# Embedding tower: a fourth block of tables read by one-hot matmuls, ids broadcast by DMA, inner groups paired, two tables split on GpSimd

### What is the reference?

```python
e = jnp.stack([tbl_0[ids[:, 0]], tbl_1[ids[:, 1]], ..., tbl_38[ids[:, 38]]], axis=1)   # 512 x 39 x 32
p, q = e[:, ROW, :], e[:, COL, :]                                                      # all pairs i < j
z = jnp.einsum('bpc,apc,bpa->bp', p, w, q)                                             # 512 x 741
h = jnp.concatenate([z, dense_ctx], axis=1)
h = jnp.maximum(h @ W_top1 + b_top1, 0.0)
h = jnp.maximum(h @ W_top2 + b_top2, 0.0)
y = h @ W_top3
```

### What does the change do?

`HOT` goes from 3 to 4: sixteen tables are read by one-hot matmuls (36 slices in place of 26, since the fourth block has ten), and six blocks are gathered (92 indirect DMAs in place of 108). The ids of the one-hot blocks are stored as int16 and come to all 128 partitions by four DMAs of ScalarE's queue, each reading one source into every partition; the matmuls and copies that spread them, and the conversion to fp16, go. A table is no longer rounded: its first bf16 part is the upper half of each float, read with a stride, and two subtractions make the other parts. VectorE does them for tables 0 and 1; GpSimd does them for tables 2 and 3, ahead of its first gather. The pairs inside two neighbouring blocks form one group of two chunks with two tiles each; each tile there is made by four 32x32 matmuls. The ring of one-hot buffers has six places in place of seven, and every gathered block is transposed two groups ahead.

```diff
-HOT = 3
+HOT = 4
-OHBUF = 7
+OHBUF = 6
+SPLIT_BY_POOL = (2, 3)
+WITHIN = [({0: None, 1: 0, 2: 0, 3: 1}, {0: 3, 1: 2, 2: 3, 3: None}),
+          ({0: 1, 1: 3, 2: 1, 3: 0}, {0: 2, 1: None, 2: None, 3: 2})]
+def within(n):
+    tiles = []
+    for met in WITHIN[n % 2]:
+        met = {q: (r if r is not None and max(q, r) < size(n) else None) for q, r in met.items()}
+        tiles.append((n, n, None, D, met))
+    return tiles
+def cell(n, tile, q):
+    r = WITHIN[n % 2][tile][q]
+    return q if r is None else r
...
-            low, high = {1: 0, 2: 0, 3: 1}, {0: 3, 1: 2, 2: 3}
-            groups.append([[(n, n, 0, 2 * D, low), (n, n, 2 * D, 2 * D, high)]])
...
+        if n % 2:
+            groups.append([within(n - 1), within(n)])
...
-AHEAD = {n: (0 if n < 5 else 2) for n in range(NBLK)}
+AHEAD = {n: 2 for n in range(NBLK)}
...
+    out = [("onehot", 0), ("onehot", 1), ("split", 0)]
+    made = 2
     for s in range(NSLICE):
         while made < min(NSLICE, s + OHBUF - 1):
+            if made in FIRST_SLICE:
+                out.append(("split", FIRST_SLICE.index(made)))
             out.append(("onehot", made))
...
+        parts_of = [(halves(table[h])[1], halves(rest[h])[1], halves(rest[h])[0]) for h in range(HOT)]
...
+        def split(engine, queue, h):
+            queue.wait_ge(table_in[h], 16)
+            engine.tensor_tensor(rest[h][:], table[h][:], parts_of[h][0], ALU.subtract).then_inc(table_rest[h], 1)
+            queue.wait_ge(table_rest[h], 1)
+            engine.tensor_tensor(parts_of[h][2], rest[h][:], parts_of[h][1], ALU.subtract).then_inc(table_low[h], 1)
...
         def _(pool):
             nc.gpsimd.memset(e_blk[P - D:P, NBLK - 1, :], 0.0).then_inc(pad_zeroed, 1)
+            for h in SPLIT_BY_POOL:
+                if h == SPLIT_BY_POOL[0]:
+                    pool.wait_ge(pad_zeroed, 1)
+                split(nc.gpsimd, pool, h)
+                pool.wait_ge(table_low[h], 1)
             pool.wait_ge(ids_in, 16)
...
         def _(act):
-            act.dma_start(hot_raw[:], hot_ids).then_inc(hot_in, 16)
             act.dma_start(row_of[:], hot_rows).then_inc(row_of_in, 16)
+            for h in range(HOT):
+                every = bass.AP(hot_ids.tensor, hot_ids.offset + h * Q * B, [[0, P], [1, Q * B]])
+                act.dma_start(hot_ids_16[:, h * Q * B:(h + 1) * Q * B], every).then_inc(hot_in[h], 16)
...
-                            last = nc.tensor.matmul(t_ps[:, T_AT[k] + at, :], w[row:row + rows, slot(n, m), :],
-                                                    e_blk[row:row + rows, n, :], start=True, stop=True)
+                            if m < n:
+                                last = nc.tensor.matmul(t_ps[:, T_AT[k] + at, :], w[row:row + rows, slot(n, m), :],
+                                                        e_blk[row:row + rows, n, :], start=True, stop=True)
+                            else:
+                                for q in range(Q):
+                                    r = cell(n, at, q)
+                                    last = nc.tensor.matmul(t_ps[D * q:D * q + D, T_AT[k] + at, :],
+                                                            w[D * r:D * r + D, slot(n, m), D * q:D * q + D],
+                                                            e_blk[D * r:D * r + D, n, :], start=True, stop=True)
```

More of the change, by code:

```diff
@@ L53, in plan @@
     for n in range(NBLK):
-        if size(n) == Q:
-            for m in range(n):
+        for m in range(n):
+            if size(n) == Q:
                 groups.append([[full(n, m, 0), full(n, m, 1)], [full(n, m, 2), full(n, m, 3)]])
-            low, high = {1: 0, 2: 0, 3: 1}, {0: 3, 1: 2, 2: 3}
-            groups.append([[(n, n, 0, 2 * D, low), (n, n, 2 * D, 2 * D, high)]])
-        else:
-            for m in range(n):
+            else:
                 groups.append([[full(n, m, r) for r in range(size(n))]])
-            low, high = {1: 0, 2: 0}, {1: 2}
-            groups.append([[(n, n, 0, 2 * D, low), (n, n, 2 * D, 2 * D, high)]])
+        if n % 2:
+            groups.append([within(n - 1), within(n)])
     return groups
@@ L122, in last_group @@
 def last_group(n):
-    return max(g for g in range(NG) if GROUPS[g][0][0][0] == n)
+    return max(g for g in range(NG) if GROUPS[g][0][0][0] == n and GROUPS[g][0][0][1] != n)
 def transpose_at(n):
-    if n == HOT:
-        return 0
     return last_group(n - 1) + 1 - AHEAD[n]
-AHEAD = {n: (0 if n < 5 else 2) for n in range(NBLK)}
+AHEAD = {n: 2 for n in range(NBLK)}
 DENSE_AT = 10
 def steps():
[L139 to L145, removed]
+    out = [("onehot", 0), ("onehot", 1), ("split", 0)]
+    made = 2
     for s in range(NSLICE):
         while made < min(NSLICE, s + OHBUF - 1):
+            if made in FIRST_SLICE:
+                out.append(("split", FIRST_SLICE.index(made)))
             out.append(("onehot", made))
@@ L150, in steps @@
         out.append(("slice", s))
-        out += early.get(s, [])
         if s == DENSE_AT:
@@ L180, with tower @@
 NORMAL_BLOCKS = NBLK - HOT
-def tower(nc, dense_t, ids_t, tables, hot_ids, hot_tables, hot_rows, which_c, w_all, w1_z, w1_dense, b1_t, w2_t, b2_t,
+def tower(nc, dense_t, ids_t, tables, hot_ids, hot_tables, hot_rows, w_all, w1_z, w1_dense, b1_t, w2_t, b2_t,
           w3_t, ident_c, select_c, out):
@@ L186, in tower @@
     bf16 = mybir.dt.bfloat16
-    fp16 = mybir.dt.float16
+    int16 = mybir.dt.int16
     int32 = mybir.dt.int32
@@ L215, in tower @@
         select = sb("select", [P, 2 * D - Q])
-        hot_raw = sb("hot_raw", [Q * HOT, B], int32)
-        hot_16 = sb("hot_16", [Q * HOT, B], fp16)
-        which = sb("which", [Q * HOT, Q * HOT, P], fp16)
         row_of = sb("row_of", [P, NSLICE])
@@ L223, in early_sb @@
                 return early.enter_context(nc.sbuf_tensor(name, shape, dt))
-            hot_ids_16 = early_sb("hot_ids_16", [P, Q * HOT * B], fp16)
+            hot_ids_16 = early_sb("hot_ids_16", [P, Q * HOT * B], int16)
             table = [early_sb(f"table{h}", [P, Q, JS[h], D]) for h in range(HOT)]
-            table_parts = [early_sb(f"table_parts{h}", [P, 3, Q, JS[h], D], bf16) for h in range(HOT)]
+            rest = [early_sb(f"rest{h}", [P, Q, JS[h], D]) for h in range(HOT)]
             onehot = early_sb("onehot", [P, OHBUF, Q * B], bf16)
@@ L241, in tower, with halves @@
         y_ps = z_ps[:, 0:P]
-        hot_ps = [z_ps[:], spare[:], z_ps[:]]
+        hot_ps = [z_ps[:], spare[:], z_ps[:], spare[:]]
+        def halves(tile):
+            two = tile[:].bitcast(bf16).rearrange("p q j (d s) -> p q j d s", s=2)
+            return two[:, :, :, :, 0], two[:, :, :, :, 1]
+        parts_of = [(halves(table[h])[1], halves(rest[h])[1], halves(rest[h])[0]) for h in range(HOT)]
         dense_ps = [t_ps[:, m, :] for m in range(H1 // P)]
         ids_in = sem("ids_in")
-        hot_in = sem("hot_in")
+        hot_in = [sem(f"hot_in{h}") for h in range(HOT)]
         row_of_in = sem("row_of_in")
@@ L254, in tower @@
         pad_zeroed = sem("pad_zeroed")
[L255 to L261, removed]
+        table_rest = [sem(f"table_rest{h}") for h in range(HOT)]
+        table_low = [sem(f"table_low{h}") for h in range(HOT)]
         onehot_ready = sem("onehot_ready")
@@ L324, in _ @@
             sp.dma_start(ids[:], ids_t).then_inc(ids_in, 16)
-            sp.dma_start(which[:], which_c).then_inc(hot_in, 16)
             for h in range(HOT):
@@ L357, in _ @@
             for step in STEPS:
[L358 to L374, removed]
+                if step[0] == "picked":
                     h = step[1]
@@ L417, in _ @@
             for step in STEPS:
[L418 to L424, removed]
+                if step[0] == "onehot":
                     s = step[1]
                     h, j = SLICES[s]
+                    if s == 0:
+                        dve.wait_ge(row_of_in, 16)
                     if j == 0:
-                        dve.wait_ge(ids_ready, Q // 2 * (h + 1))
+                        dve.wait_ge(hot_in[h], 16)
                     if s >= OHBUF:
@@ L434, in _ @@
                                             row_of[:, s:s + 1], None, ALU.is_equal).then_inc(onehot_ready, 1)
[L435 to L446, removed]
+                elif step[0] == "split" and step[1] not in SPLIT_BY_POOL:
+                    split(nc.vector, dve, step[1])
                 elif step[0] == "group":
@@ L503, in spare_free @@
                 if USE[step] == 0:
-                    pe.wait_ge(e_hot, min(HOT, 2))
+                    pe.wait_ge(e_hot, HOT)
                 else:
@@ L511, in _ @@
             for step in STEPS:
[L512 to L523, removed]
+                if step[0] == "slice":
                     s = step[1]
@@ L532, in _ @@
                         if j == 0:
-                            pe.wait_ge((table_high, table_mid, table_low)[i], h + 1)
+                            if i == 0:
+                                pe.wait_ge(table_in[h], 16)
+                            else:
```

(10 more changed lines are left out.)

### What does the profiler show before the change?

One profiled execution on the slowest core, in us unless ns is written; L12 is line 12 of the kernel. 1 busy time (PEld: TensorE's weight loads), 2 busy tenths in 40 slices (PEclk: granted clock), 3 DMA queues, 4 the chain that ended last, 5 costly groups with the idle time before them and its releaser, 6 DMA issues.

```text
span 195.8 us, 3359 instructions
## 1 busy us (share of the span) xinstructions
PE 169.5 (87%) x1428; PEld 51.2 (26%) x1428; DVE 140.4 (72%) x128; ACT 38.2 (19%) x56; POOL 125.1 (64%) x129
## 2 busy tenths in 40 slices
PE   2489989979959399949898999987999899999994
PEld 0024433211222122211223222332223222223441
DVE  0499997798959167936798779957999569981500
ACT  2793631100011201121111021121111220001312
POOL 4787878777777777777777777777899970000000
PEclk9999999999999879996999999999999999999999
DMA  5999910001100010000110100000100000000000
GB/s 132 374 381 395 368 24 13 17 13 15 15 16 12 13 13 17 13 13 13 17 14 13 17 13 12 15 14 13 17 0 0 5 0 0 0 3 0 0 0 2
DMA packets 6248, 9.86 MB, mean 50 GB/s; under 512 B 2877, under 2 KB 4865, under 8 KB 6105
## 3 DMA queue, kind: packets, MB, share of 16 engines
q1 hardware_dynamic: 2464, 7.83, 10.9%
q0 software_dynamic: 3456, 1.78, 5.6%
q10 hardware_dynamic: 312, 0.04, 0.2%
HBM read 9.63 MB, written 0.00 MB: 49 GB/s over the span
## 4 chain that ended last, share of the span: by engine, by line
POOL 39%; PE 38%; issue 14%; DVE 3%; DMA 2%; ACT 1%
POOL e_nat L301 39%; PE t_ps L594 14%; PE z_ps L496 12%; PE spare L569 4%; PE t_ps L600 4%; PE t_ps L623 4%; DVE prod L466 3%; DMA e_nat<-in_tbl,ids_sb 1%; DMA ids_sb<-in_ids 1%; PE spare L556 1%; ACT part L389 1%; ACT prod L409 0%; PE z_ps L631 0%; ACT y L412 0%
## 5 line engine op out<-in xcount | busy, mean ns | idle before, releaser
L466 DVE TENSOR_TENSOR prod<-t_ps,e_blk 128x1024 f32<-128x1024 f32 (+1 forms) x91 | 112.0, 1273 | 32.3 <-PE t_ps L594 28.9
L301 POOL DMA_INDIRECT e_nat<-in_tbl,ids_sb x108 | 104.5, 968 | 34.5 <-issue 32.6
L594 PE MATMUL t_ps<-e_blk,w_sb 32*128 32x512 f32 (+1 forms) x382 | 63.9, 658 | 7.4 <-DVE prod L466 6.2
L496 PE MATMUL z_ps<-prod,select 128*32 128x512 f32 x382 | 52.4, 620 | 0.0
L594 PEld LDWEIGHTS t_ps<-e_blk,w_sb 32*128 32x128 f32 (+1 forms) x382 | 17.3, 186 | 39.7 <-DVE prod L466 32.8
L389 ACT COPY part<-spare 128x512 f32<-128x512 f32 x16 | 9.4, 585 | 67.1 <-PE spare L569 67.1
L316 POOL TENSOR_TENSOR h<-h,part 128x512 f32<-128x512 f32 x16 | 19.9, 1285 | 0.4 <-ACT part L389 0.3
L569 PE MATMUL spare<-z,w 128*32 128x256 f32 x256 | 19.1, 379 | 0.0
L433 DVE TENSOR_SCALAR onehot<-hot_ids,row_of 128x2048 bf16<-128x2048 f16 x26 | 18.0, 754 | 0.5 <-ACT hot_ids L362 0.5
L496 PEld LDWEIGHTS z_ps<-prod,select 128*32 128x32 f32 x382 | 7.7, 109 | 37.8 <-DVE prod L466 25.1
L535 PE MATMUL z_ps<-onehot,table_parts 128*32 128x512 bf16 x216 | 13.7, 416 | 0.0
(11 more groups left out here) (26 smaller groups left out, 42.3 us busy)
## 6 DMA issues: line engine op xcount, KB each, us to landing
e_nat<-in_tbl,ids_sb POOLq DMA_INDIRECT x108, 2.4
w<-in_w_z SPq DMA_DIRECT2D x1, 1536.0 KB
w_sb<-in_w SPq DMA_DIRECT2D x2, 640.0 KB, 11.1
table<-in_hot_table SPq DMA_DIRECT2D x2, 512.0 KB, 4.8
w_sb<-in_w SPq DMA_DIRECT2D x1, 960.0 KB, 9.2
w_sb<-in_w SPq DMA_DIRECT2D x1, 704.0 KB, 7.2
table<-in_hot_table SPq DMA_DIRECT2D x1, 640.0 KB, 7.0
w_sb<-in_w SPq DMA_DIRECT2D x1, 576.0 KB
```

The costliest lines, as they stand in the source:

```text
L301: pool.indirect_dma_start(out=e_nat[:, n - HOT, bt, f % Q, :], out_offset=None, in_=tables[ORDER[f]], in_offset=bass.IndirectOffsetOnAxis( ...
L466: nc.vector.tensor_tensor(prod[:, PROD_AT[k]:PROD_AT[k] + n, :], t_ps[:, T_AT[k]:T_AT[k] + n, :], by, ALU.mult).then_inc(prod_ready, 1)
L496: last = nc.tensor.matmul(z_ps[D * g:D * (g + 1), :], select[:, D - Q - at:2 * D - Q - at], prod[:, PROD_AT[k] + t - FIRST_TILE[k], :], st ...
L594: last = nc.tensor.matmul(t_ps[:, T_AT[k] + at, :], w[row:row + rows, slot(n, m), :], e_blk[row:row + rows, n, :], start=True, stop=True)
```

### How long did it take before?

| | before |
|---|---|
| median of 3 runs | 199.66 us (198.0 to 199.71) |
| profiled execution | 197.6 us, span 195.8 us |
| TensorE (PE) busy | 169.5 us, 87% |
| VectorE (DVE) busy | 140.4 us, 72% |
| GpSimd (POOL) busy | 125.1 us, 64% |
| ScalarE (ACT) busy | 38.2 us, 19% |
| read from HBM | 9.63 MB |

### What was predicted before the run?

The prediction took GpSimd's row of gathers to set the end, with TensorE and VectorE about equally full behind it. Later gathers at +3.5 us less 3 us from pairing gave about +0.5 us: 200 us, in 194.5 to 207 us.

### What happened to the run time?

Slower: a run takes 1.2% more time than it did.

The changed kernel took 200.87 us (median of 13 runs), the kernel before 198.19 us beside it: a ratio of 1.0119, 95% interval 1.0092 to 1.0147. Three of the 13 runs were slower, at 203.75 to 204.44 us; they count in the median and not in the ratio. The profiled execution took 201.28 us, span 199.3 us, which is 3.5 us more than before's 195.8 us.

A forecast was written before the change was run, and what follows sets the result against it.

The forecast's parts named there:

- slower by over 1%: Whole kernel against the one before: slower outcome given chance 0.37, beside faster 0.30 and within 1% 0.33.
- The sum that led there: Whole kernel: +3.5 us for later gathers, less 3 us for paired inner groups, about +0.5 us.
- The gathers start near 27 us, 3.5 us later for block 4.: GpSimd, after splitting two tables: block 4's gathers begin near 27 us instead of 23.4 us, about 3.5 us later.
- The landing of table 2: Table load before GpSimd's splits: with 2 MB of ids beside the tables, estimated to land at 13 us.
- The subtractions: GpSimd's four table-splitting operations, 1280 elements a partition: 3.2 us each scaled from its additions, 12.8 us in all.
- the mean of 1.26 us a gather: GpSimd before the change: 80 gathers between 3.18 and 106.9 us, about 1.26 us each; block 3's 16 taken as 20.2 us.
- Pairing the inner groups saves 2 to 3 us behind the gate.: TensorE's inner groups: two pairs behind the gate, with fewer bubbles, save 2 to 3 us.
- The forecast of 1 us a pair: TensorE: a half-filled group takes as long as a full one, so pairing saves about 1 us a pair.
- TensorE and VectorE to be about equally full: Stretch behind block 7's landing before the change: the kernel runs on these two engines for another 89 us.
- Ten more one-hot slices fall into time that the gathers leave free.: One-hot stage: ten added slices at 0.75 us fit in time the gathers leave free, adding nothing to the sum.
- The rival that was named: VectorE's one-hots and GpSimd's subtractions delay each other; subtractions double, gathers start near 40 us, about 210 us; no separate chance.

### Why was the prediction right in its number and wrong in its steps?

The forecast was 200 us, 194.5 to 207, with slower by over 1% the likeliest of three nearly equal chances; the kernel took 200.87 us, 1.2% above the kernel before. The sum that led there said about +0.5 us, and the spans of the two traces differ by 3.5 us. One of its terms had the wrong sign, one was put in the wrong place, and one was taken as zero. That the number came so close was luck, and part of the luck was the base: the sum was added to 199.66 us, the median of three runs, and beside the changed kernel the kernel before took 198.19 us.

**The main cause of the measured time** is that splitting two tables on GpSimd costs twice. It holds the gathers back to 24.81 us (the table lands at 13.27 us, and the four subtractions follow), and it holds up VectorE's one-hots, so that VectorE's first product, which opens the long stage of groups, comes at 50.43 us; without the subtractions it came at 40.09 us, and in the kernel before at 35.38 us. Both paths reach the transposes of block 8, the last full block, within about 2 us of each other, and so undoing one gives little: with only a quarter of the gathers made the kernel took 199.5 us, and without subtractions on GpSimd but with gathers as late, 200.8 us. With VectorE making all the splits, which undoes both, the kernel took 195.97 us, 1.1% below the kernel before. The rest of the change makes it faster, and this one part costs 4.9 us and turns the sign.

**"The gathers start near 27 us, 3.5 us later for block 4."** The landing of table 2 was sized well (13 us; 13.3 in the trace), although before the change two other tables, of 512 KB each, had gone ahead of it, and the forecast counted no large transfer there. The subtractions were not: 2.64 to 2.95 us each, not the 3.2 us scaled from additions of 512 elements. The Trainium skill, GPSIMD Engine Reference, section 3.1, gives 4,497 ns for 2,048 elements of a two-input operation, from which one would estimate 2.8 us for 1,280; the trace agrees better with that than with the scaling. And the mean of 1.26 us a gather hid that the first sixteen before, beside the loads and the one-hots, took from 3.18 to 25.23 us (1.38 us each). So block 4's gathers began 0.4 us earlier than before, not 3.5 us later.

**"Pairing the inner groups saves 2 to 3 us behind the gate."** The forecast of 1 us a pair was right: over five pairs TensorE's time for the inner tiles fell from 11.3 to 5.8 us, and with the inner groups unpaired the kernel took 203.94 us, 3.1 us more. The place was wrong. Behind the gate (the landing of the last full block's gathers, after which its transposes run) the work grew from 67.1 to 71.2 us: pairing puts off the inner pairs of block 6 until block 7 is done, and, as the transposes are now counted from the last group with another block, one more such group lies behind them. With block 8's transposes 0.63 us earlier and 4.1 us more behind them, the span is 3.5 us longer. The forecast also held TensorE and VectorE to be about equally full behind block 7's landing; there, before, TensorE was busy 82.4 us of 88.9 and VectorE 60.9.

**"Ten more one-hot slices fall into time that the gathers leave free."** This step failed: the term was zero. From the first one-hot to the first product it took 26.4 us before (8.95 to 35.38) and 42.2 us after (8.25 to 50.43). Ten slices at 0.75 us are 7.5 us of it. Blocking is another 8.3 us: one-hots were busy 30.5 us, against 24.3 us in the kernel without GpSimd's subtractions, and one subtraction of VectorE took 3.33 us against 1.21. The other small terms about cancel against the kernel before. Against the kernel without GpSimd's subtractions, where the first product came 10.3 us earlier, blocking is 8.3 us of it and waiting for TensorE the other 2.0: VectorE waited 0.87 us in the middle of its one-hots, and 3.91 us in place of 2.78 ahead of the first product. The free time was used up: from 50.43 us on TensorE waited for the gathers of blocks 6 to 8 only 0.96, 1.61 and 1.51 us.

**The rival that was named**, the two engines holding each other up at 210 us, was half right. VectorE was held. GpSimd's subtractions were not doubled: they took 2.64 to 2.95 us, so that the gathers began at 24.81 us and not near 40 us. How much of the 2.64 us was waiting is not shown, as no run has such a subtraction with VectorE idle. The Trainium skill, SBUF — State Buffer, Who interferes with whom, says that where a VectorE instruction needs the ports it shares with GpSimd, whoever starts first keeps them for the whole instruction and the other blocks; the trace agrees for VectorE, with a one-hot of 2.80 us beside a subtraction of 2.64 us, and about 0.7 us once GpSimd had gone back to gathering.

### What carries over to other kernels?

Work that is moved to GpSimd to relieve VectorE can stop VectorE: look at what VectorE runs in that stretch, and price the move on both engines (here 10.9 us of subtractions on GpSimd cost VectorE 8.3 us). When two paths end within about 2 us of each other, removing one of two causes shows little (here 1.4 us and 0.1 us, and 4.9 us together); test them apart and together before either is cleared. Pairing half-filled groups is a gain for the engine, but it puts off the work of the first of the pair: count what then lies behind the last wait.

### What was not expected of the hardware?

- GpSimd's indirect DMAs do not hold VectorE up: beside them a one-hot took about 0.75 us in every kernel here. The gathers gave way a little: most took 1.02 us as long as VectorE made one-hots (to 46.5 us in the changed kernel, to 37.3 us without GpSimd's subtractions) and 0.94 us from there on. Beside subtractions a one-hot took up to 2.80 us.
- A one-hot from int16 ids ran as fast as one from fp16: a mean of 747 ns in the kernel with all splits on VectorE, 754 ns before.
- TensorE's granted clock in the changed kernel was 0.59 in the mean from 24.80 to 33.84 us, after TensorE had been busy for 7.53 of the 12.69 us before it, and 1.00 from 33.84 us on. From 25 to 30 us it was 0.50, the lower level, 1.2 GHz; a one-hot matmul took up to 634 ns in place of 379. Without GpSimd's subtractions the clock was 1.00 up to the first product. So the 2.0 us that VectorE waited longer for TensorE in the changed kernel may be the clock's; no run separates it.

```profile
12.11:24.80 12.69, 7.53 (x88) 2.36 (x88) 12.69 (x8) 0.58 (x1) 10.88 (x4) 0.89 1.04 395
24.80:33.84 9.04, 6.18 (x64) 2.21 (x68) 8.14 (x12) 0.74 (x2) 7.20 (x7) 0.59 0.63 238
33.84:50.43 16.59, 16.55 (x296) 7.85 (x288) 12.68 (x20) 3.44 (x6) 12.92 (x13) 1.00 0.09 15
```
